# Pairs of gathered tiles prepared one place ahead of TensorE, and three biases as TensorE products

## Chip, cores and metric

The kernel runs on one core of a Trainium2 chip. The metric is device time in microseconds of one launch. TensorE, VectorE, ScalarE, GpSimd and SyncE (whose only work here is to issue loads and stores) run their own instruction streams side by side and wait for each other by semaphores.

## What is computed

For 2500 rows of width 512, after a layer norm (`xn`), the kernel adds a relational graph network and linear attention, and then a two-of-eight expert layer:

```python
# graph network: 16 relation matrices, a self matrix, 42500 messages summed by target row
H_all = einsum('rod,nd->rno', W_rel, xn) + b_rel[:, None, :]
gnn = relu(xn @ W_self.T + b_self + segment_sum(H_all[rel, tails], heads) + segment_sum(H_all[rel + R, heads], tails))
# linear attention, 8 heads, on layer_norm(xn) * gamma + beta
qkv = xm @ qkv_w.T + qkv_b
q, k = elu(q) + 1, elu(k) + 1
kv = einsum('bhnd,bhne->bhde', k, v); k_sum = sum(k, axis=2)
att = (einsum('bhnd,bhde->bhne', q, kv) / (q . k_sum + 1e-8)) @ out_w.T + out_b + xn
x = x + gnn + att
x = x + ffn(layer_norm(x))     # each row: its best two of 8 experts
```

(The reference names it with more steps; the sums are the same.)

## The kernel before

Rows lie in 20 tiles of 128. Every product of full precision is made of three fast ones: each operand is split in a high part (rounded by ScalarE, `ACT.Copy` into a float32r tile) and a low part (VectorE, operand minus high part), and `three` issues for each of the four chunks of 128 in the contraction high x high, high x low, low x high. A projection of a tile is thus 12 products of 128x512.

**GNN stage.** 17 matrices times 20 tiles are projected in order (`q`, `i`). VectorE adds the bias on the way out of PSUM (`evict`) and SyncE stores the tile to `h_heads` (first 8 relations) or `h_tails` (last 8). Messages are sorted by target row into 372 *pairs* of gathered tiles. For a pair `st`:

- GpSimd gathers two tiles of 128 rows by indirect DMA into buffer `st % 4` of `G`, once TensorE is done with pair `st - 4`. Pairs below `SH` = 186 come from `h_heads`, the others from `h_tails`, which must be complete.
- ScalarE rounds both into `spp[:, st % 2]` (`hi_pair`, L536), once the rows are there and TensorE is done with pair `st - 2`.
- VectorE builds the two one-hot matrices (`st_pre`, L1072) and makes the low parts in place of the gathered rows (L1075; `Gr` is the same memory as `G`).
- TensorE issues four products 128x512 (`pair`, L715 and L716) into one of two banks, once VectorE has made the low parts and has added pair `st - 2`.
- VectorE adds the bank to the rows that the pair belongs to (`st_add`, L1081), one or two pairs later.

The first 186 pairs are spread over the last 8 relations of the GNN stage (`pairs_of_tile`), the other 186 over the attention phase.

**Attention phase.** A hand-written schedule of `STEPS` = 44 steps, each of 8 places `s`. `stage(it)` says which tile is at which part of the work in step `it`. Every engine runs through the same steps and places in this order, each with its own instructions, and waits only by semaphores:

- A (steps 1 to 40, each tile twice): row load, normalisation on ScalarE at place 1 (L559), transposes on TensorE at place 2 (L786), gamma and beta on ScalarE at place 7 (`xm_part`, L566) and rounding (L573). The low part follows in the next step (L) on VectorE at place 0 (L1201).
- B, C (steps 2 to 22; K/V half): key projection at place 1 into bank 2, VectorE adds the bias into `kb` at place 5 (L1218), ScalarE takes exp and relu of it at place 6 (L604, L605), VectorE combines them at place 7 (L1227). Value projection at place 3; ScalarE copies it at place 7 (L619). The products of keys and values are summed in banks 5 and 6 at place 0 of the next step (L767).
- Q, U, O, V, Y (steps 22 to the end; Q half): query projection at place 1 (`psb[2]`), bias at place 5 (L1223), exp and relu at place 6 (L608, L609), combined at place 7 (L1232); queries transposed at place 3 (L798), copied by ScalarE at place 7 behind `xm_part` (L615), multiplied by the keys-values matrix at place 7 (L817), behind the transposes of the result of the tile before (L746); output projection at place 4; residual rows scaled by ScalarE at place 5 (`y_res`, L577), their bias (L1175) and the output (L1177) added by VectorE at place 0.
- In steps 1 to 16, at places 2 and 6, a product for the expert layer's bias (L760) with matrices of 1 MB that SyncE loads every second step.

`pair_of_step(it, s)` puts 4 or 5 pairs in each step from step 2 on, at places 1, 3, 5, 7 and, where there are five, 0. On every engine the pair comes **after** the other work of its place:

```python
for s in range(8):
    ...                       # the work of place s on this engine
    st = pair_of_step(it, s)
    if st is not None:
        hi_pair(st)           # ScalarE; st_pre, st_add on VectorE; pair on TensorE
```

Of the kernel before, what the change touches and what calls it, by code (L numbers as in the profile page):

```python
# [5 lines left out]
F32 = mybir.dt.float32  # L6
# [7 lines left out]
P = 128  # L14
# [13 lines left out]
NP = 2 * SH  # L28
NX = 8
# [59 lines left out]

STEPS = 44  # L90


def build(nc, x, src, dst, et, w_all, b_all, gam_col, bet_col, insT, gate, rmod, gamw, betw, out,
          hh_d, ht_d, xn_d, tab_d):
    with ExitStack() as ctx:
# [29 lines left out]
        msg = sb("msg", [P, 4 * D], I32)  # L125
        HS = sb("HS", [P, HB, D])
# [44 lines left out]
        kR, kb = xb[:, 34, :], xb[:, 35, :]  # L171
# [61 lines left out]
        def pair_bank(st):  # L233
            return psb[6 + st % 2 if st < SH else st % 2]
# [62 lines left out]
        def _(sp):  # L297
# [24 lines left out]
            for q in range(NQ):  # L322
                for i in range(NT):
                    if i == 0:
# [3 lines left out]
                        load_b(sp, ORDER[q + 1], (q + 1) % 2)  # L328
# [31 lines left out]
            def step(it, A=None, L=None, B=None, C=None, Q=None, U=None, O=None, V=None, Y=None):  # L360
# [3 lines left out]
                if it == 0:  # L364
# [156 lines left out]
        def _(act):  # L521
# [62 lines left out]
            def step(it, A=None, L=None, B=None, C=None, Q=None, U=None, O=None, V=None, Y=None):  # L584
# [10 lines left out]
                for s in range(8):  # L595
                    if s == 1 and A is not None:
# [3 lines left out]
                    if s == 5 and V is not None:  # L600
                        y_res(V)
                    if s == 6 and B is not None:
                        act.wait_ge(S("m_k2"), B + 1)
                        act.activation(kE, kb, ACT.Exp, bias=vbias[:, B:B + 1])  # L604
                        act.activation(kR, kb, ACT.Relu, bias=vbias[:, B:B + 1]).then_inc(S("m_e"), 1)  # L605
# [76 lines left out]
        def _(pe):  # L682
            def three(ps, lh, ll, rh, rl):
                for k in range(KC):
                    a = pe.matmul(ps, lh(k), rh(k), start=k == 0, stop=False)  # L685
# [53 lines left out]
            def proj(ps, s, q, name):  # L739
                three(ps, lambda k: mxh(s)[:, k * P:(k + 1) * P], lambda k: mxl(s)[:, k * P:(k + 1) * P],  # L740
                      lambda k: hi_of(q, k), lambda k: lo_of(q, k)).then_inc(S(name), 1)
# [7 lines left out]
            def o_proj(O):  # L749
                pe.wait_ge(S("o_lo"), O + 1)  # L750
                wait(pe, "m_y", O)
                proj(psb[3][:], 1, QO, "o_p")

            def step(it, A=None, L=None, B=None, C=None, Q=None, U=None, O=None, V=None, Y=None):
                for s in range(8):
                    if 1 <= it <= 16 and s in (2, 6):
                        c = 2 * (it - 1) + s // 4
# [12 lines left out]
                    if s == 1 and B is not None:  # L770
                        if B == 0:
                            pe.wait_ge(S("w_lo"), KC * (QK + 1))
                        pe.wait_ge(S("m_lo"), B + 1)
                        wait(pe, "m_k2", B)
                        proj(psb[2][:], 0, QK, "m_k")
                    if s == 1 and Q is not None:
                        if Q == 0:
                            pe.wait_ge(S("w_lo"), KC * (QQ + 1))
# [673 lines left out]
```

## Time and profile before

| | |
|---|---|
| Median of 3 runs | 2358.01 us (2349.97 to 2359.72) |
| The profiled execution | 2343.53 us, its span 2341.8 us |
| TensorE busy, of the span | 89% |
| VectorE, ScalarE, GpSimd busy | 77%, 31%, 57% |
| Mean granted TensorE clock | 0.94 of full |
| GNN stage until | about 1277 us |
| Attention phase | about 1277 to 2014 us |

The profile is one execution. Busy times of matmuls overlap, as one starts before the one ahead of it has ended, so a row's mean duration is longer than the time from start to start. In a row of a timeline the first number is the start, the second the duration, and in brackets stands how long the engine sat idle before it and what released it. Line numbers are those of the kernel before.

### The profile page before, as it was taken

How to read it: one execution, taken by the hardware profiler on the slowest of the kernel's cores; microseconds unless marked ns; L12 is line 12 of the kernel's file. 1: busy time of each engine (PE TensorE's matmuls, PEld its weight loads, DVE VectorE, ACT ScalarE, POOL GpSimd, SP SyncE). 2: the span in 40 equal slices, each digit the busy share in tenths (PEclk: the TensorE clock that was granted, in tenths of full speed). 3: DMA queues.
4: the chain of work that ended last, by engine and by line, in shares of the span. 5: the costliest groups of instructions: out<-in, count | busy, mean ns of one | idle time of the engine just before them, and what ended most of it. 6: DMA issues, size and time to landing. Idle time of an engine off the chain costs nothing. (4 is left out here: it accounts for less than half of the span.)

```text
span 2341.8 us, 29861 instructions
## 1 busy us (share of the span) xinstructions
PE 2084.8 (89%) x9564; PEld 1620.7 (69%) x9564; DVE 1812.3 (77%) x3623; ACT 733.5 (31%) x1022; POOL 1328.0 (57%) x1198
## 2 busy tenths in 40 slices
PE   5999899999999999999998888887688888558995
PEld 4878777777787887878876566666566766456871
DVE  5698988998888888888887576676688888784446
ACT  4100000000023333333332454555466655441110
POOL 1007777777367777777775465576566656103225
PEclk9999999999999999999999799998799999778995
DMA  5533322222067878877878565555565556434547
GB/s 202 177 113 114 113 91 78 90 88 73 21 208 246 247 235 247 248 243 238 249 243 208 179 208 168 172 171 149 157 185 172 179 179 157 140 126 140 165 142 243
DMA packets 175698, 398.54 MB, mean 170 GB/s; under 512 B 35368, under 2 KB 35752, under 8 KB 175544
## 3 DMA queue, kind: packets, MB, share of 16 engines
q0 software_dynamic: 77216, 218.64, 33.4%
q1 hardware_dynamic: 98328, 177.99, 21.6%
q8 instruction: 79, 1.29, 0.2%
q14 instruction: 75, 0.61, 0.1%
HBM read 283.99 MB, written 112.53 MB: 169 GB/s over the span
## 5 line engine op out<-in xcount | busy, mean ns | idle before, releaser
L685 PE MATMUL ps<-Wh,xTh 128*128 128x512 f32 x1600 | 649.1, 406 | 21.5 <-DVE Wl L289 9.8
L687 PE MATMUL ps<-Wh,xTl 128*128 128x512 f32 x1600 | 631.3, 395 | 0.0
L686 PE MATMUL ps<-Wl,xTh 128*128 128x512 f32 x1600 | 631.3, 395 | 0.0
L495 POOL DMA_INDIRECT G<-h_tails,tbl x372 | 431.9, 1161 | 298.4 <-PE ps L716 204.8
L536 ACT ACTIVATE spp<-G 128x1024 fp32r<-128x1024 f32 x372 | 391.9, 1057 | 656.4 <-PE ps L716 305.5
L495 POOL DMA_INDIRECT G<-h_heads,tbl x372 | 458.5, 1233 | 194.6 <-issue 122.2
L1075 DVE TENSOR_TENSOR Gr<-G,spp 128x1024 fp32r<-128x1024 f32 x372 | 454.4, 1222 | 141.0 <-ACT spp L536 140.6
L475 POOL DMA_INDIRECT table_scratch<-msg x333 | 332.3, 998 | 220.6 <-DVE msg L1005 119.3
L715 PE MATMUL ps<-spp,ohr 128*128 128x512 f32 x744 | 313.0, 421 | 123.1 <-DVE acc L1081 121.4
L685 PEld LDWEIGHTS ps<-Wh,xTh 128*128 128x128 f32 x1600 | 305.2, 191 | 93.0 <-DVE Wl L289 10.7
L687 PEld LDWEIGHTS ps<-Wh,xTl 128*128 128x128 f32 x1600 | 304.3, 190 | 67.3
L686 PEld LDWEIGHTS ps<-Wl,xTh 128*128 128x128 f32 x1600 | 305.1, 191 | 62.5
L1066 DVE TENSOR_TENSOR HS<-ps,brd 128x512 f32<-128x512 f32 x320 | 220.5, 689 | 136.0 <-PE ps L687 126.7
L716 PE MATMUL ps<-Gr,ohr 128*128 128x512 f32 x744 | 301.3, 405 | 0.0
L715 PEld LDWEIGHTS ps<-spp,ohr 128*128 128x128 f32 x744 | 142.9, 192 | 193.4 <-DVE Gr L1075 150.5
L1081 DVE TENSOR_TENSOR acc<-ps,acc 128x512 f32 x372 | 254.7, 685 | 9.5 <-DVE acc L1081 5.8
L285 ACT ACTIVATE Wh<-Wraw 128x512 fp32r<-128x512 f32 x80 | 49.5, 623 | 560.7 <-DMA Wraw<-in_w_all 453.3
L1072 DVE TENSOR_TENSOR ohr<-iotaf,tbl 128x256 fp32r<-128x256 f32 x372 | 157.7, 424 | 24.6 <-PE ps L716 24.3
L716 PEld LDWEIGHTS ps<-Gr,ohr 128*128 128x128 f32 x744 | 144.3, 194 | 25.7
L508 POOL DMA_INDIRECT HS<-xn_scratch,fts x47 | 45.3, 963 | 152.6 <-PE ps L891 98.7
L707 PE MATMUL ps<-G 128*128 128x372 f16 x666 | 120.8, 322 | 0.0
L1019 DVE TENSOR_SCALAR G<-G 128x128 f16<-128x128 f16 x333 | 110.5, 332 | 0.0
(263 smaller groups left out, 2423.4 us busy)
## 6 DMA issues: line engine op xcount, KB each, us to landing
h_heads<-HS SPq DMA_DIRECT2D x160, 256.0 KB, 2.0
h_tails<-HS SPq DMA_DIRECT2D x160, 256.0 KB, 3.7
Wraw<-in_w_all SPq DMA_DIRECT2D x84, 256.0 KB, 3.8
xb<-xn_scratch SPq DMA_DIRECT2D x60, 256.0 KB, 3.6
h_heads<-Wraw SPq DMA_DIRECT2D x47, 256.0 KB, 2.0
xb<-in_betw SPq DMA_DIRECT2D x8, 1024.0 KB, 7.2
G<-h_heads,tbl POOLq DMA_INDIRECT x372, 4.6
G<-h_tails,tbl POOLq DMA_INDIRECT x372, 3.9
```

Of the source, the lines that this page charges most:

```text
L475: pool.indirect_dma_start(out=tab_d, out_offset=bass.IndirectOffsetOnAxis(ap=adr[:, c:c + 1], axis=0), in_=pay[:, c, :], in_offset=None).t ...
L495: pool.indirect_dma_start(out=to, out_offset=None, in_=hh_d if st < SH else ht_d, in_offset=bass.IndirectOffsetOnAxis(ap=tbl[:, t, 0:1], a ...
L536: act.activation(spp[:, st % 2], both(G, st), ACT.Copy).then_inc(S("st_hi"), 1)
L685: a = pe.matmul(ps, lh(k), rh(k), start=k == 0, stop=False)
L686: a = pe.matmul(ps, lh(k), rl(k), start=False, stop=False)
L687: a = pe.matmul(ps, ll(k), rh(k), start=False, stop=k == KC - 1)
L715: pe.matmul(ps, ohr[:, st % 2, j, :], spp[:, st % 2, j, :], start=j == 0, stop=False)
L716: a = pe.matmul(ps, ohr[:, st % 2, j, :], Gr[:, 2 * (st % 4) + j, :], start=False, stop=j == 1)
L1066: dve.tensor_tensor(to, psb[i % HB][:], brd[:, q % 2, :], ALU.add).then_inc(S("h_ev"), 1)
L1072: dve.tensor_tensor(ohr[:, st % 2], iotaf[:].unsqueeze(1).to_broadcast([P, 2, P]), loc[:, 2 * st:2 * st + 2, 1].unsqueeze(2).to_broadcast( ...
L1075: dve.tensor_tensor(both(Gr, st), both(G, st), spp[:, st % 2].bitcast(F32), ALU.subtract).then_inc(S("st_lo"), 1)
L1081: dve.tensor_tensor(acc[:, bass.ds(col, D)], pair_bank(st)[:], acc[:, bass.ds(col, D)], ALU.add).then_inc(S("st_ad"), 1)
```

## The change

The pairs: ScalarE and VectorE take the pair of the next place (`pair_after`) at the beginning of a place, ahead of its other work; TensorE takes it where it did. VectorE adds an earlier pair before it prepares the next one, not after. The GNN stage takes 176 pairs (`SA`), the attention phase 196, from step 0 on. The key, query and output biases are loaded once as rows, split into a high and a low row, and added by a product of a 2x128 matrix of ones and the two rows, which opens the projection's sum in PSUM. Exp and relu read PSUM themselves, at place 5; the residual rows go to place 6. The expert layer's bias products move from steps 1 to 16 to steps 3 to 18. The key bias of the GNN loop's last load, the query bias's and the output bias's loads to all partitions are gone.

```diff
+SA = SH - 10
+STEPS = 44
@@ pairs_of_tile
-    at = [SH * max(0, t - first) // (last - first) for t in (n, n + 1)]
+    at = [SA * max(0, t - first) // (last - first) for t in (n, n + 1)]
@@ pair_of_step
-    first, steps = 2, 44
-    if it < first or s % 2 == 0 and s:
+    if not 0 <= it < STEPS:
         return None
-    a, b = (SH * (t - first) // (steps - first) for t in (it, it + 1))
-    n = b - a
-    at = (1, 3, 5, 7, 0)[:n]
-    order = sorted(at)
-    return SH + a + order.index(s) if s in order else None
+    a, b = ((NP - SA) * t // STEPS for t in (it, it + 1))
+    places = sorted((1, 3, 5, 7, 0, 4)[:b - a])
+    return SA + a + places.index(s) if s in places else None
+
+def pair_after(it, s):
+    return pair_of_step(it + (s + 1) // 8, (s + 1) % 8)
@@ SyncE
-                        load_b(sp, ORDER[q + 1], (q + 1) % 2)
+                        if q + 1 < NQ:
+                            load_b(sp, ORDER[q + 1], (q + 1) % 2)
@@ SyncE, step 0
+                    for j, m in enumerate((WK, WQ, WO)):
+                        sp.dma_start(HS[0:2, j, :], b_all[m:m + 1, :].to_broadcast([2, D])).then_inc(S("b_rows"), 16)
@@ SyncE, steps
-                if it % 2 == 0 and 2 <= it <= 14:
-                    load_bw(it // 2)
+                if it % 2 == 0 and 4 <= it <= 16:
+                    load_bw(it // 2 - 1)
-                if it == 22:
-                    sp.wait_ge(S("m_k2"), NT)
-                    load_b(sp, WQ, 1)
                 if it == 23:
-                    sp.wait_ge(S("kvs_ok"), 1)
-                    load_b(sp, WO, 0)
                     load_y(0)
@@ ScalarE, step
                 for s in range(8):
+                    st = pair_after(it, s)
+                    if st is not None:
+                        hi_pair(st)
...
-                    if s == 5 and V is not None:
+                    if s == 6 and V is not None:
                         y_res(V)
-                    if s == 6 and Q is not None:
-                        act.wait_ge(S("m_k2"), NT + Q + 1)
-                        act.activation(kE, kb, ACT.Exp)
-                        act.activation(kR, kb, ACT.Relu).then_inc(S("m_e"), 1)
+                    if s == 5 and Q is not None:
+                        act.wait_ge(S("m_k"), NT + Q + 1)
+                        act.wait_ge(S("m_k3"), NT + Q)
+                        act.activation(kE, psb[2][:], ACT.Exp)
+                        act.activation(kR, psb[2][:], ACT.Relu).then_inc(S("m_e"), 1)
...
-                    st = pair_of_step(it, s)
-                    if st is not None:
-                        hi_pair(st)
@@ TensorE
-            def proj(ps, s, q, name):
+            def proj(ps, s, q, name, bias=None):
+                if bias is not None:
+                    pe.matmul(ps, onr, HSr[0:2, bias, :], start=True, stop=False)
...
-                        wait(pe, "m_k2", B)
-                        proj(psb[2][:], 0, QK, "m_k")
+                        wait(pe, "m_e", B)
+                        proj(psb[2][:], 0, QK, "m_k", bias=0)
-                    if 1 <= it <= 16 and s in (2, 6):
-                        c = 2 * (it - 1) + s // 4
+                    if 3 <= it <= 18 and s in (2, 6):
+                        c = 2 * (it - 3) + s // 4
@@ VectorE
+            def bias_row(j):
+                dve.wait_ge(S("b_rows"), 48)
+                b = HS[0:2, j, :]
+                ch(dve.tensor_copy(bh, b))
+                ch(dve.tensor_tensor(bl, b, bh.bitcast(F32), ALU.subtract))
+                ch(dve.tensor_scalar(bl, bl, ident[0:2, 1:2], None, ALU.mult))
+                dve.scalar_tensor_tensor(HSr[0:2, j, :], bh.bitcast(F32), ident[0:2, 0:1], bl, ALU.mult, ALU.add).then_inc(S("b_row"), 1)
@@ VectorE, y(O)
-                ch(dve.tensor_tensor(yb, yb, brd[:, 0, :], ALU.add))
@@ VectorE, step
                 for s in range(8):
+                    st = pair_after(it, s)
+                    if st is not None:
+                        if st >= SA + 2:
+                            st_add(st - 2)
+                        st_pre(st)
                     if s == 0 and L is not None:
...
-                        dve.tensor_tensor(kb, psb[2][:], brd[:, 1, :], ALU.add).then_inc(S("m_k2"), 1)
+                    if s == 6 and 1 <= it < 4:
+                        bias_row(it - 1)
...
-                    st = pair_of_step(it, s)
-                    if st is not None:
-                        st_pre(st)
-                        if st >= SH + 2:
-                            st_add(st - 2)
```

The output projection gets `bias=2` and the query projection `bias=1` in the same way. `pair_bank` changes banks at `SA`.

## Rows read from the trace of the kernel before

**Rows 1.** Busy time by engine, granted clock and DMA share of three stretches.

```profile
core 0: us, PE busy (x) PEld busy (x) DVE busy (x) ACT busy (x) POOL busy (x), PEclk, DMA share, GB/s
1000.00:1200.00 200.00, 199.54 (x865) 161.06 (x864) 168.38 (x244) 68.92 (x70) 153.16 (x122) 1.00 0.79 241
1308.00:1634.50 326.50, 283.24 (x1237) 208.89 (x1236) 220.42 (x315) 171.54 (x260) 201.15 (x169) 0.93 0.57 174
1665.80:1969.50 303.70, 256.27 (x1268) 207.85 (x1269) 261.99 (x416) 187.16 (x289) 186.03 (x166) 0.95 0.57 172
```

**Rows 2.** Two lines that run once a step: durations, first and last start.

```profile
L1227 DVE SCALAR_TENSOR_TENSOR xb<-xb x20: 676/682/700, 1308.0 to 1634.5; 128x512 f32<-128x512 f32 x20
L1232 DVE SCALAR_TENSOR_TENSOR xb<-xb x20: 676/682/687, 1665.8 to 1969.5; 128x512 f32<-128x512 f32 x20
```

**Rows 3.** Groups of instructions, Q half: busy us, mean ns, idle before.

```profile
L1075 DVE TENSOR_TENSOR Gr<-G,spp 128x1024 fp32r<-128x1024 f32 x84 | 102.5, 1220 | 37.7 <-ACT spp L536 37.7
...
L715 PE MATMUL ps<-spp,ohr 128*128 128x512 f32 x168 | 73.3, 437 | 56.9 <-DVE acc L1081 55.3
```

**Rows 4.** The same view, K/V half.

```profile
L495 POOL DMA_INDIRECT G<-h_tails,tbl x169 | 202.8, 1200 | 125.7 <-PE ps L716 87.9 <-issue 37.8
...
L536 ACT ACTIVATE spp<-G 128x1024 fp32r<-128x1024 f32 x84 | 87.9, 1053 | 146.0 <-PE ps L716 80.1 <-DMA G<-h_tails,tbl 65.7 <-issue 0.2
```

**Rows 5.** Timeline of VectorE where the halves meet.

```profile
1663.14 0.69 DVE L1223 TENSOR_TENSOR xb<-ps,brd 128x512 f32<-128x512 f32 x1 [6.52 <-DMA brd<-in_b_all]
```

**Rows 6.** Timeline of TensorE, Q half, after an idle time.

```profile
1814.35 0.47 PE L715 MATMUL ps<-spp,ohr 128*128 128x512 f32 x1 [2.82 <-DVE acc L1081]
...
1814.94 0.63 PE L715 MATMUL ps<-spp,ohr 128*128 128x512 f32 x1
1815.37 0.63 PE L716 MATMUL ps<-Gr,ohr 128*128 128x512 f32 x1
...
1818.30 0.39 PE L685 MATMUL ps<-xTh 128*128 128x512 f32 x1
```

**Rows 7.** Timeline of TensorE, Q half: where the parts of a step start.

```profile
1819.69 0.39 PE L715 MATMUL ps<-spp,ohr 128*128 128x512 f32 x1
...
1820.62 0.60 PE L786 MATMUL ps<-ident,xb 128*128 128x128 f32 x4
...
1822.43 0.39 PE L685 MATMUL ps<-Wh,xTh 128*128 128x512 f32 x1
...
1826.10 0.60 PE L746 MATMUL ps<-ident,xb 128*128 128x128 f32 x4
...
1829.47 0.39 PE L685 MATMUL ps<-xTh 128*128 128x512 f32 x1
```

**Rows 8.** Timeline of ScalarE in the same step.

```profile
1820.87 1.06 ACT L536 ACTIVATE spp<-G 128x1024 fp32r<-128x1024 f32 x1 [3.02 <-PE ps L716]
1821.83 0.62 ACT L608 ACTIVATE xb<-xb 128x512 f32<-128x512 f32 x1
...
1822.87 1.49 ACT L566 ACTIVATE xb<-ps,bcol,gcol 128x128 f32<-128x128 f32 x4
...
1824.93 0.58 ACT L615 ACTIVATE xb<-ps 128x512 f32<-128x512 f32 x1
```

**Rows 9.** Timeline of VectorE in the same step.

```profile
1821.96 1.23 DVE L1075 TENSOR_TENSOR Gr<-G,spp 128x1024 fp32r<-128x1024 f32 x1 [0.71 <-ACT spp L536]
1823.10 0.69 DVE L1081 TENSOR_TENSOR acc<-ps,acc 128x512 f32 x1
```

**Rows 10.** Timeline of TensorE, K/V half.

```profile
1376.54 1.02 PE L760 MATMUL ps<-xb 128*8 128x512 f32 x2
1377.49 0.66 PE L786 MATMUL ps<-ident,xb 128*128 128x128 f32 x4
...
1386.07 0.38 PE L767 MATMUL ps<-xb 128*128 128x128 f32 x2
...
1387.77 0.48 PE L685 MATMUL ps<-Wh,xTh 128*128 128x512 f32 x1
```

**Rows 11.** DMA issues of the page: count, median us from issue to landing.

```profile
G<-h_tails,tbl POOLq DMA_INDIRECT x372, 3.9
```

More of the change, by code:

```diff
@@ L125, in build @@
         msg = sb("msg", [P, 4 * D], I32)
+        with nc.sbuf_tensor("HSr", [P, HB, D], F32R) as HSr:
+            pass
         HS = sb("HS", [P, HB, D])
@@ L170, in build @@
         zb, zz, xmf, kt, vt, kE = (xb[:, i, :] for i in range(6, 12))
-        kR, kb = xb[:, 34, :], xb[:, 35, :]
+        kR = xb[:, 34, :]
+        onr = xTl[0:2, 15 * D:15 * D + P]
+        bh, bl = xTl[0:2, 2 * D:3 * D], xb[0:2, 23, :]
         kvs = xb[:, 36, :].rearrange("p (k c) -> p k c", k=KC)
@@ L599, in step @@
                         o_hi(V)
-                    if s == 5 and V is not None:
+                    if s == 6 and V is not None:
                         y_res(V)
[L602 to L605, printed above, removed]
-                    if s == 6 and Q is not None:
-                        act.wait_ge(S("m_k2"), NT + Q + 1)
-                        act.activation(kE, kb, ACT.Exp)
-                        act.activation(kR, kb, ACT.Relu).then_inc(S("m_e"), 1)
+                    if s == 5 and B is not None:
+                        act.wait_ge(S("m_k"), B + 1)
+                        wait(act, "m_k3", B)
+                        act.activation(kE, psb[2][:], ACT.Exp, bias=vbias[:, B:B + 1])
+                        act.activation(kR, psb[2][:], ACT.Relu, bias=vbias[:, B:B + 1]).then_inc(S("m_e"), 1)
+                    if s == 5 and Q is not None:
[3 more added lines that the diff above has]
+                        act.activation(kR, psb[2][:], ACT.Relu).then_inc(S("m_e"), 1)
                     if s == 7 and A is not None:
@@ L682, in _, with three @@
         def _(pe):
-            def three(ps, lh, ll, rh, rl):
+            def three(ps, lh, ll, rh, rl, first=True):
                 for k in range(KC):
-                    a = pe.matmul(ps, lh(k), rh(k), start=k == 0, stop=False)
+                    a = pe.matmul(ps, lh(k), rh(k), start=first and k == 0, stop=False)
                     a = pe.matmul(ps, lh(k), rl(k), start=False, stop=False)
@@ L737, in _ @@
                         pair(st)
-            def proj(ps, s, q, name):
+            def proj(ps, s, q, name, bias=None):
+                if bias is not None:
+                    pe.matmul(ps, onr, HSr[0:2, bias, :], start=True, stop=False)
                 three(ps, lambda k: mxh(s)[:, k * P:(k + 1) * P], lambda k: mxl(s)[:, k * P:(k + 1) * P],
-                      lambda k: hi_of(q, k), lambda k: lo_of(q, k)).then_inc(S(name), 1)
+                      lambda k: hi_of(q, k), lambda k: lo_of(q, k),
+                      first=bias is None).then_inc(S(name), 1)
             def o_tr(O):
@@ L751, in o_proj @@
                 wait(pe, "m_y", O)
-                proj(psb[3][:], 1, QO, "o_p")
+                proj(psb[3][:], 1, QO, "o_p", bias=2)
             def step(it, A=None, L=None, B=None, C=None, Q=None, U=None, O=None, V=None, Y=None):
                 for s in range(8):
-                    if 1 <= it <= 16 and s in (2, 6):
-                        c = 2 * (it - 1) + s // 4
+                    if 3 <= it <= 18 and s in (2, 6):
+                        c = 2 * (it - 3) + s // 4
                         e, k = c // KC, c % KC
@@ L778, in step @@
                             pe.wait_ge(S("w_lo"), KC * (QQ + 1))
+                            pe.wait_ge(S("b_row"), 2)
                         pe.wait_ge(S("m_lo"), NT + Q + 1)
-                        pe.wait_ge(S("m_k2"), NT + Q)
-                        proj(psb[2][:], 0, QQ, "m_k")
+                        pe.wait_ge(S("m_e"), NT + Q)
+                        proj(psb[2][:], 0, QQ, "m_k", bias=1)
                     if s == 2 and A is not None:
@@ L825, in _ @@
             pe.wait_ge(S("zeros"), 1)
-            pe.wait_ge(S("st_ad"), SH)
+            pe.wait_ge(S("st_ad"), SA)
             for b in (5, 6):
@@ L1213, in step @@
                         kv_end()
-                    if s == 5 and B is not None:
-                        if B == 0:
-                            dve.wait_ge(S("b_in1"), 16 * 9)
-                        dve.wait_ge(S("m_k"), B + 1)
-                        dve.tensor_tensor(kb, psb[2][:], brd[:, 1, :], ALU.add).then_inc(S("m_k2"), 1)
-                    if s == 5 and Q is not None:
-                        if Q == 0:
-                            dve.wait_ge(S("b_in1"), 16 * 10)
-                        dve.wait_ge(S("m_k"), NT + Q + 1)
-                        dve.tensor_tensor(kb, psb[2][:], brd[:, 1, :], ALU.add).then_inc(S("m_k2"), 1)
+                    if s == 6 and 1 <= it < 4:
+                        bias_row(it - 1)
                     if s == 7 and B is not None:
```

11 lines of the change are left out of this document (6 added, 5 removed).

## Prediction

> **What bounds the kernel now.** I read the granted clock and busy shares by stage first [rows 1]. While the relations are projected, TensorE is busy 199.54 of 200 us at full clock: work taken out of that stage is worth its own length. In the attention phase no engine is full: TensorE 87% and VectorE 68% busy while keys and values are made (K/V half), TensorE 84% and VectorE 86% while queries and outputs are made (Q half). So order and waits set the time there. The instances of one VectorE instruction that runs once per step give the step [rows 2]: (1634.5 - 1308.0) / 19 = 17.18 us in the K/V half and (1969.5 - 1665.8) / 19 = 15.98 us in the Q half. The groups of the Q half [rows 3] name the waits: VectorE sat 37.7 us in front of the low parts (L1075) until ScalarE had the high part, TensorE 56.9 us in front of the pair products (L715) until VectorE had added an earlier pair. In the K/V half ScalarE waited 65.7 us for gathered rows, and a gather costs GpSimd 1.20 us and 37.8/169 = 0.22 us of issue, so 2.84 us a pair [rows 4].
>
> **What the change does, part by part.**
>
> *Fewer VectorE instructions.* 40 key or query bias adds and 20 output bias adds leave VectorE, 0.69 us each [rows 5]; TensorE gets 60 products more. None is in this trace. From below: nothing. From above: a product at the half clock, 0.43 us [rows 6]. A projection of 12 products takes 3.67 us with the pair behind it, 2.73 without [rows 7], so 0.23 each; I take 0.23 (same 512 columns). The row operand has only two partitions. The Trainium skill, "TensorE: Matmul & The Clock Gate", section "Why this matters for your kernels", says a contraction over 32 rows takes as long as one over 128; by its issue gap for 512 columns the product is estimated at 0.22 us, 0.01 from mine; a price by rows used would make it free. No row here settles it. A projection becomes 2.96.
>
> *The order in a step.* Before, ScalarE and VectorE take the pair of a place after that place's other work; now they take the next place's pair ahead of this place's work. The scratch of the high part has two buffers, so the high part of a pair waits until TensorE is done with the pair two back, and everything behind it on ScalarE waits too. Two places suffer. At place 7 the pair of the next step's place 0 (20 of 44 steps have one) now stands ahead of the normalised rows (L566), their rounding and the copy of transposed queries (L615), which TensorE needs at place 7. At place 0 the pair of place 1 stands ahead of the low part of the rows (L1201), without which place 1's projection can't start. The Trainium skill, same page, its table of specifications, calls the queues of ScalarE and VectorE strictly first in first out. The trace agrees where high parts run in program order [rows 8]. By that rule a blocked high part blocks all that follows; with a queue that let ready work pass, the stalls below would vanish (rival B).
>
> *A Q step with no place-0 pair behind it.* TensorE from the start of the query projection: 2.96, pair 0.93, two transposes and a pair 1.81, output projection 2.96, pair 0.94 [rows 7]: 9.6 us. A pair releases ScalarE 1.18 us after its start (1819.69 to 1820.87) [rows 7, 8]. The pair of place 3 starts at 4.7 and is done at 5.9; ScalarE's exponentials end at 6.3; then high part 0.96, residual rows (estimated 0.7, from 0.52 for an exponential), rows to queries 2.64 with 0.14 to reach TensorE: 10.7 us. TensorE idles 1.1. Then transposes, query products and the pair of place 7, 3.37 together [rows 7], 1.0 of it the pair: 14.05 us.
>
> *A Q step with one.* The pair of place 5 starts at 8.7, is done at 9.9. Only then high part 0.96, rows to queries 2.64 + 0.14: 13.7. TensorE idles 4.1 us. With 2.37 until the pair of place 7 starts and 1.18 until it is done: 17.2. Then high part until VectorE may go 1.09, low part 1.14 [rows 8, 9], low rows 0.7 and 0.1: the next projection starts at 20.2. After an idle time of 2.82 us the trace shows 3.4 us of products that start 0.43 apart, the granted 1.2 GHz, and then durations of 0.39 again, 2.4 GHz [rows 6]; that loses up to 1.7 us. I add 1.3 for the first idle time and none for the second: 21.5 us. Nine of the 19 intervals are such: 10 x 14.05 + 9 x 21.5 = 334 against 303.7. **+30 us.** Unslowed it is +19, with 1.7 for either idle time +49.
>
> *A K/V step.* Projection 2.96, pair 1.0, bias-weight product 0.95, transposes 0.45, projection 2.8: the pair of place 3 starts at 8.2, is done at 9.4 [rows 7, 10]. Then high part 0.96, rows, rounding and values 2.6, high part of the next place 1 1.09, low part 1.14, low rows 0.75: 15.9. With a place-0 pair, the gather for place 1 starts at 9.4, takes 2.84 on GpSimd, lands by 15.5 (3.9 from the second issue [rows 11]): 15.5 + 3.0 = 18.5. 10 x 15.9 + 9 x 18.5 = 325.5 against 326.5: **0 us**. Bounds: 7% of half clock in 283 us of products given back, -20; each step a late landing more, +20.
>
> *Ten pairs move.* The GNN stage has 176 instead of 186, four products of 0.23 each: **-9.4 us**, certain as TensorE is full there. They go to steps 0 and 1, where before nothing of pairs ran. The first projection then has nine pairs ahead; four are gathered, five come at 2.84 us behind the first landing: by this sum the first projection starts 6 us later in the phase, **+6**. Three bias rows split by VectorE in steps 1 to 3, four instructions near 0.69 each; the first lies in idle time, two delay keys and low rows: **+2.5**. SP issues three small loads more ahead of the first bias-weight load; behind them are the rows of step 1, which the pairs cover.
>
> *Loads that go.* The query bias was awaited 6.52 us by VectorE at the change of halves [rows 5], with place 5's pair behind it; it isn't loaded any more, and the half clock after it goes too: **-9**. Late next is the row load of step 22, behind a weight load on SP. The last two output tiles lose their bias add: **-1.4**.
>
> Sum: 30 + 0 - 9.4 + 6 + 2.5 - 9 - 1.4 = +19 us. The profiled execution took 2343.53 us around a span of 2341.8, so 2362; the median shown is 2358.01, 14 above it, and on that basis I predict 2377.
>
> **The rivals.** Differences under 0.5% (12 us) can't be told from none here.
> A, above: the step before a place-0 pair stretches past 20 us. 2370 to 2400, chance 0.42.
> B, faster: such a step costs only the pair's own 0.94, since relief of VectorE and early pairs decide. This needs the pair of place 5 done before ScalarE reaches the place-0 pair, that is TensorE ahead of ScalarE by more than 2 us. Q half 19 x 14.05 + 9 x 0.94 = 275 (-28); with the K/V half at -20 and -11 from the rest: 2358 - 59 = 2299. For it: the waits for VectorE in [rows 3] are 56.9 / 19 = 3 us a step. Against: program order. Chance 0.22 for all under 2346.
> C, a draw: stalls as in A at full clock (+19), clock back in the K/V half (-20), rest -11: 2346; with half of that clock 2356. Chance 0.23.
> D: as A, and both idle times fall to the half clock, and gathers, now wanted a place earlier, land late behind the 1 MB loads in the K/V half: 49 + 20 - 11: 2416. Chance 0.13. For it: the 65.7 us of [rows 4].
>
> So faster 0.22, same 0.23, slower 0.55. The range reaches from the middle of B to D: 2320 to 2415. A's own is 2366 to 2400. The products' bounds (0 to 0.43) lie inside: 60 x 0.2 = 12 us.
>
> **What would show it.** In the Q half, steps of two kinds, near 14 and over 20 us; TensorE idle about 4 us ahead of the transposes L746 with ScalarE as releaser, and 2 us ahead of a query projection with the low rows L1201 as releaser; L715 hardly waiting for VectorE; the GNN stage 9 us shorter; no wait for brd at the change of halves; VectorE's busy share in the Q half under 80%. Wrong it is if the long steps stay under 18 us: then the high parts weren't blocked where I put them.

## Result: 4.2% slower, 2453 us

The changed kernel took 2453.21 us (median of 4 runs, 2443.30 to 2461.81); the kernel before, beside it, 2353.99 (4 runs). The ratio is 1.0425, 95% interval [1.0368, 1.0482]. I had predicted 2377 with a range up to 2415: the direction holds, the size does not. The profiled run has a span of 2453.2 us at a mean granted clock of 0.905, against 2341.8 and 0.940. (The profiled execution of the kernel before is faster than its median, so the spans differ by 111.4 us where the medians differ by 99.)

Windows of the changed kernel, with the columns of [rows 1]; its K/V half runs from 1319.1 to 1688.2 and its Q half from 1708.8 to 2082.1:

```profile
1319.10:1688.20 369.10, 327.88 (x1255) 226.78 (x1255) 215.32 (x303) 170.35 (x257) 213.81 (x169) 0.85 0.52 157
1708.80:2082.10 373.30, 315.86 (x1307) 243.07 (x1308) 247.31 (x383) 184.08 (x285) 212.04 (x168) 0.81 0.48 143
```

kt, the tile of finished keys or queries, is made once per step by VectorE. Its instances answer to [rows 2]:

```profile
L1243 DVE SCALAR_TENSOR_TENSOR xb<-xb x20: 671/684/685, 1319.1 to 1688.2; 128x512 f32<-128x512 f32 x20
L1248 DVE SCALAR_TENSOR_TENSOR xb<-xb x20: 681/684/685, 1708.8 to 2082.1; 128x512 f32<-128x512 f32 x20
```

From first and last kt of either half, the 111.4 us of span divide so:

| stretch | before | after | difference | predicted |
|---|---|---|---|---|
| up to the first kt | 1308.0 | 1319.1 | +11.1 | -1 |
| K/V half (19 steps) | 326.5 | 369.1 | +42.6 | 0 |
| change of halves | 31.3 | 20.6 | -10.7 | -9 |
| Q half (19 steps) | 303.7 | 373.3 | +69.6 | +30 |
| rest | 372.3 | 371.1 | -1.2 | -1.4 |

VectorE has less to do, as meant, but only by 15 us: 247.3 instead of 262.0 in the Q half. That its busy share falls from 86% to 66% is mostly the longer half.

**What grew is TensorE's busy time.** In the K/V half it went from 283.2 to 327.9 us, and the time in which TensorE stood still stayed as it was: 43.3 us before (326.5 - 283.2), 41.2 now. In the Q half busy time went from 256.3 to 315.9 and idle time from 47.4 to 57.4. The biases are 57 products more in the two halves; the rest of the growth is products at the half clock. A mean clock of 0.81 between the levels 1 and 0.5 is 38% of 373.3 us at half, 142 us; before it was 10% of 303.7, 30 us [rows 1]. In the K/V half it is 30%, 111 us, against 14%, 46 us. If TensorE was busy in all of the 177 us more at half clock, half of them, 88 us, are lost; that is an estimate from above.

**Where the Q half waits.** The chief waits of that stretch (us in total, times, longest):

```profile
ACT spp L540 <- PE ps L722: 140.3, 38, 7.3
...
DVE acc L1093 <- PE ps L722: 117.9, 44, 7.1
...
PE ps L755 <- ACT xb L624: 33.8, 17, 3.7
...
PE ps L747 <- DVE xTl L1225: 16.4, 10, 2.3
```

The 55.3 us which TensorE waited ahead of the pair products for VectorE [rows 3] are gone. Two other waits stand there: ahead of the output's transposes (L755, L746 before) for the copy of the transposed queries (L624, L615 before), and ahead of the query projection, whose first product is now the bias (L747), for the low rows (L1225, L1201 before). Timeline of TensorE through one such place:

```profile
1844.96 0.39 PE L722 MATMUL ps<-Gr,ohr 128*128 128x512 f32 x1
1849.09 1.11 PE L755 MATMUL ps<-ident,xb 128*128 128x128 f32 x4 [3.73 <-ACT xb L624]
...
1853.27 0.77 PE L721 MATMUL ps<-spp,ohr 128*128 128x512 f32 x1
...
1855.12 0.46 PE L721 MATMUL ps<-spp,ohr 128*128 128x512 f32 x1
...
1858.38 0.57 PE L747 MATMUL ps<-HSr,xTl 2*128 2x512 f32 x1 [2.10 <-DVE xTl L1225]
...
1859.90 0.63 PE L693 MATMUL ps<-xTh,xTl 128*128 128x512 f32 x1
1860.33 0.63 PE L691 MATMUL ps<-xTh 128*128 128x512 f32 x1
...
1862.29 0.39 PE L693 MATMUL ps<-xTh,xTl 128*128 128x512 f32 x1
```

ScalarE at the same place:

```profile
1845.44 1.06 ACT L540 ACTIVATE spp<-G 128x1024 fp32r<-128x1024 f32 x1 [2.44 <-PE ps L722]
1846.40 1.49 ACT L570 ACTIVATE xb<-ps,bcol,gcol 128x128 f32<-128x128 f32 x4
...
1848.45 0.58 ACT L624 ACTIVATE xb<-ps 128x512 f32<-128x512 f32 x1
1855.41 1.06 ACT L540 ACTIVATE spp<-G 128x1024 fp32r<-128x1024 f32 x1 [6.38 <-PE ps L722]
```

VectorE:

```profile
1855.45 0.69 DVE L1093 TENSOR_TENSOR acc<-ps,acc 128x512 f32 x1 [7.10 <-PE ps L722]
...
1856.50 1.23 DVE L1087 TENSOR_TENSOR Gr<-G,spp 128x1024 fp32r<-128x1024 f32 x1
1857.64 0.69 DVE L1225 TENSOR_TENSOR xTl<-xb,xTh 128x512 fp32r<-128x512 f32 x1
```

This is a relay. ScalarE, in place 7, takes the high part of the next place-0 pair first and waits for the pair of place 5 to leave TensorE (1845.44). The rows and the query copy stand behind it, so TensorE stops for 3.73 us. Then ScalarE and VectorE, in place 0, take the pair of place 1 first and wait for the pair of place 7, which TensorE could only run after that stop (1855.4). The low rows come behind, and TensorE stops 2.10 us more. Behind both stops its 512-column products start 0.43 us apart instead of 0.23, the 1.2 GHz level of its clock. Over the whole half eight of the first kind of stop took 3.7 us each. The second kind took 1.35 us six times and 1.7 to 2.3 us four times, so the place shown has one of the longer ones.

**In the K/V half** the same relay has a victim the prediction did not name. VectorE and TensorE:

```profile
1513.64 1.22 DVE L1087 TENSOR_TENSOR Gr<-G,spp 128x1024 fp32r<-128x1024 f32 x1
1514.77 0.68 DVE L1243 SCALAR_TENSOR_TENSOR xb<-xb 128x512 f32<-128x512 f32 x1
```

```profile
1515.51 0.49 PE L776 MATMUL ps<-xb 128*128 128x128 f32 x2 [1.48 <-DVE xb L1243]
...
1519.30 0.79 PE L747 MATMUL ps<-HSr,xTl 2*128 2x512 f32 x1
1520.02 0.80 PE L691 MATMUL ps<-Wh,xTh 128*128 128x512 f32 x1
...
1524.03 0.46 PE L691 MATMUL ps<-Wh,xTh 128*128 128x512 f32 x1
```

The keys kt stand behind a pair's low part, the key-value products wait 1.48 us (9 such waits, 16.1 us, longest 4.0), and the bias product, nine products of the key projection and the pair ahead of them run at the half clock until 1524. TensorE's waits in this half, first before, then changed:

```profile
PE ps L715 <- DVE acc L1081: 43.3, 25, 3.5
```

```profile
PE ps L776 <- DVE xb L1243: 16.1, 9, 4.0
...
PE ps L721 <- DVE Gr L1087: 11.8, 18, 1.5
...
PE ps L747 <- DVE xTl L1225: 9.7, 11, 1.3
```

With 10 more waits of 3.3 us in all ahead of the key-value products the sums are alike, 43 and 41 us. But there are 48 waits instead of 25, at other places, and the mean clock is 0.85 instead of 0.93. Why the same idle time went with a lower clock is not shown.

### The profile page after: what moved, and what is told of

Its sections match the earlier page's. It is cut to its first block and busy times, and to the rows that moved or that the text cites. A ratio compares the mean times of both kernels' runs of the same rounds, so it can differ in the third digit from the quotient of the medians.

```text
span 2453.2 us, 29970 instructions
## 1 busy us (share of the span) xinstructions
PE 2197.1 (90%) x9624; PEld 1679.8 (68%) x9624; DVE 1789.2 (73%) x3576; ACT 731.4 (30%) x1022; POOL 1373.0 (56%) x1198
## 5 line engine op out<-in xcount | busy, mean ns | idle before, releaser
L691 PE MATMUL ps<-Wh,xTh 128*128 128x512 f32 x1600 | 663.2, 415 | 17.0 <-DVE Wl L295 9.9
L499 POOL DMA_INDIRECT G<-h_tails,tbl x372 | 470.9, 1266 | 346.3 <-PE ps L722 260.4
L693 PE MATMUL ps<-Wh,xTl 128*128 128x512 f32 x1600 | 641.0, 401 | 0.0
L692 PE MATMUL ps<-Wl,xTh 128*128 128x512 f32 x1600 | 640.6, 400 | 0.0
L499 POOL DMA_INDIRECT G<-h_heads,tbl x372 | 465.9, 1252 | 216.6 <-issue 119.5
L721 PE MATMUL ps<-spp,ohr 128*128 128x512 f32 x744 | 325.1, 437 | 43.8 <-DVE Gr L1087 41.7
L692 PEld LDWEIGHTS ps<-Wl,xTh 128*128 128x128 f32 x1600 | 311.4, 195 | 63.2
L722 PE MATMUL ps<-Gr,ohr 128*128 128x512 f32 x744 | 310.0, 417 | 0.0
L721 PEld LDWEIGHTS ps<-spp,ohr 128*128 128x128 f32 x744 | 152.2, 205 | 106.4 <-DVE Gr L1087 72.1
L722 PEld LDWEIGHTS ps<-Gr,ohr 128*128 128x128 f32 x744 | 151.9, 204 | 29.3
```

What stands on the lines that cost most here:

```text
L499: pool.indirect_dma_start(out=to, out_offset=None, in_=hh_d if st < SH else ht_d, in_offset=bass.IndirectOffsetOnAxis(ap=tbl[:, t, 0:1], a ...
L691: a = pe.matmul(ps, lh(k), rh(k), start=first and k == 0, stop=False)
L692: a = pe.matmul(ps, lh(k), rl(k), start=False, stop=False)
L693: a = pe.matmul(ps, ll(k), rh(k), start=False, stop=k == KC - 1)
L721: pe.matmul(ps, ohr[:, st % 2, j, :], spp[:, st % 2, j, :], start=j == 0, stop=False)
L722: a = pe.matmul(ps, ohr[:, st % 2, j, :], Gr[:, 2 * (st % 4) + j, :], start=False, stop=j == 1)
```

## Experiments

Times are medians; the ratio is to the kernel before on the same chip. Stretches are those of the table above, each from that kernel's own kt rows.

**The change in parts.** First only the biases: products as in the change, pairs as before. Then only the order: 186 pairs from step 2 and biases on VectorE as before. Then only the shift of ten pairs.

> The kernel before with the three biases as TensorE products only; pairs, their places and their order as before. Theory 1 (the order of the pairs on ScalarE and VectorE causes the loss): the products cost TensorE up to 60 x 0.42 = 25 us, 60 VectorE adds and the awaited bias load (9 us) go: 2320 to 2365 us, at or under the kernel before. Theory 2 (the two-row products cause it, by their 0.42 us from start to start and by projections that run at the half clock behind them): most of the +100 us is here, 2400 to 2450.

> The kernel before with the pairs taken one place ahead on ScalarE and VectorE only; 186 pairs from step 2 on, biases on VectorE. Theory 1: 2420 to 2480 us, with Q steps of over 20 us wherever a place-0 pair follows. Theory 2: 2340 to 2380.

> The kernel before with 176 pairs in the GNN stage and 196 from step 0 of the attention phase on (and the expert-bias products two steps later); order and biases as before. Both theories: the GNN stage 9 us shorter, the first key step up to 12 us later after it: 2340 to 2365 us. A third theory, that the moved pairs cause a good part of the +11 us until the first keys: 2365 to 2375.

Measured: 2335.1 (0.9917 [0.9888, 0.9945]), 2449.2 (1.0408 [1.0359, 1.0456]) and 2361.4 (1.0026 [1.0001, 1.0051]). So the order of the pairs alone carries a loss of the whole size: its K/V half took 370.2 us and its Q half 366.4. The biases alone gain 0.8%, and the shift costs 0.3%, at most 0.5%. (By medians the three parts add up to +87 us, where the change has +99.) The order has two parts which no run separates: pairs a place ahead, and on VectorE the addition of the earlier pair first.

**The two places mended.** The change, but at place 7 the next place-0 pair comes last on both engines, and at place 0 the low rows come first:

```
 for s in range(8):                      # VectorE; ScalarE likewise at place 7
     st = pair_after(it, s)
+    if s == 0 and L is not None: low rows
-    if st is not None:
+    if st is not None and s != 7:
         st_add(st - 2); st_pre(st)
-    if s == 0 and L is not None: low rows
     ...
+    if st is not None and s == 7:
+        st_add(st - 2); st_pre(st)
```

> The changed kernel, but at place 7 the pair of the next place 0 comes behind the other work of that place on ScalarE and VectorE, and at place 0 the low part of the rows comes ahead of the pair of place 1. Theory 1: the 3.7 us and 2.1 us idle times of TensorE in the Q half go, and the half clock behind them: 2300 to 2370 us. Theory 2: 2400 to 2450, since the products stay.

Measured: 2321.0, ratio 0.9860 [0.9812, 0.9908]: two positions in the program turn 4.2% slower into 1.4% faster. Its windows of the two halves:

```profile
1316.20:1629.20 313.00, 289.19 (x1255) 199.14 (x1255) 214.35 (x304) 169.90 (x257) 217.12 (x169) 0.97 0.60 186
1648.80:1950.00 301.20, 277.95 (x1311) 213.37 (x1312) 247.95 (x383) 184.48 (x285) 205.30 (x169) 0.94 0.59 178
```

Then each mend alone.

> The changed kernel with only one of the two mends: at place 7 the pair of the next place 0 is taken behind the rest of that place on ScalarE and VectorE; at place 0 the pair of place 1 still goes ahead of the low rows (L1225). Nothing is left out. Theory 1 (the order at places 0 and 7, with TensorE's lower clock behind each stall): the 3.7 us idle ahead of the transposes of the output goes, the idle ahead of the bias product (1.3 to 2.1 us) stays in both halves; that is the larger part of the 132 us between the changed kernel (span 2453.2) and the one with both mends (2319.7): 2345 to 2390 us. Theory 1b (the low rows matter more than place 7): over 2400.

> The changed kernel with only the other mend: at place 0 the low rows come ahead of place 1's pair on VectorE; the place-0 pair still goes ahead of place 7's own work on both engines. Nothing is left out. Theory 1: TensorE's idle ahead of the bias product goes in both halves, the 3.7 us ahead of the transposes stay: 2400 to 2430 us. Theory 1b: under 2380. If the two mends add up, the gains of this run and of mend7 against the changed kernel sum to about 132 us; if one stall hides the other, they sum to less.

| kernel | us | K/V half | Q half |
|---|---|---|---|
| changed | 2453.2 | 369.1 | 373.3 |
| place 7 mended | 2386.1 | 360.2 | 315.4 |
| place 0 mended | 2424.4 | 359.6 | 356.9 |
| both | 2321.0 | 313.0 | 301.2 |

Place 7 is worth 67 us, place 0 29, both 132. They do more than add, and the surplus lies in the K/V half: either alone gives 9 us there, both together 56. In that half either mend leaves one kind of stop in full, with place 7 mended 20.6 us ahead of the bias product, with place 0 mended 14.6 us ahead of the key-value products, and the granted clock at 0.88 and 0.86; with both it is 0.97.

**The fifth pair elsewhere.** `sorted((1, 3, 5, 7, 0, 4)[:b - a])` became `sorted((1, 3, 5, 7, 4, 0)[:b - a])`, so nothing is taken ahead at place 7.

> The changed kernel with the fifth pair of a step at place 4 in place of place 0, so nothing stands ahead of place 7's own work. Nothing is left out. Theory 1: like mend7, the wait at place 7 goes and the low rows still wait behind place 1's pair in every step: 2340 to 2400 us. Rival (the steps with five pairs are long wherever the fifth stands, because ScalarE and VectorE make each pair only when the second pair before it has left TensorE): within 10 us of the changed kernel, 2443 to 2463.

Measured: 2450.3 (1.0396 [1.0358, 1.0434]), with 356.2 us in the K/V half and 381.1 in the Q half. The rival was right: as it stood, my theory of two unlucky places falls. TensorE and ScalarE of this kernel in the Q half:

```profile
1887.11 0.63 PE L809 MATMUL ps<-ident,xb 128*128 128x128 f32 x4 [2.71 <-DVE xTl L1184]
...
1897.41 1.12 PE L755 MATMUL ps<-ident,xb 128*128 128x128 f32 x4 [3.51 <-ACT xb L624]
```

```profile
1888.76 1.06 ACT L540 ACTIVATE spp<-G 128x1024 fp32r<-128x1024 f32 x1 [3.17 <-PE ps L722]
1889.72 0.58 ACT L617 ACTIVATE xb<-ps 128x512 f32<-128x512 f32 x1
...
1893.06 1.06 ACT L540 ACTIVATE spp<-G 128x1024 fp32r<-128x1024 f32 x1 [2.27 <-issue]
...
1896.78 0.58 ACT L624 ACTIVATE xb<-ps 128x512 f32<-128x512 f32 x1
```

Now the output's low rows (L1184) stand behind the pair of place 4, a new stop of 2.71 us, and the exponentials (L617) wait behind the pair of place 5, then the rows of place 7 behind its own pair: the query copy is late again. Any place's own work that stands behind a pair taken ahead waits until the second pair before has left TensorE.

**The clock apart from the stops.** Throwaway products, `matmul(ps2, w[:, 0:P], w, start=True, stop=True)`, ahead of the three waits: 5 ahead of the low rows in every step, 5 ahead of kt and 14 ahead of the output's transposes in steps with a place-0 pair.

> The changed kernel with throwaway products on TensorE ahead of its three stalls (5 of 512 columns ahead of the waits for the low rows and for kt in steps with a place-0 pair, 14 ahead of the transposes of the output in such steps), into the bank of the key and query projection, which is free then. No output changes. The stalls stay as they are; TensorE is busy in most of them. Theory 1: the lower clock behind the stalls is most of what they cost. TensorE stood at half clock for about 109 us of the K and V half and 119 us of the Q half against 39 and 43 before (from the mean clocks 0.86, 0.83, 0.94, 0.93), which is some 70 us of slowed work: clock over 0.93 and 2380 to 2415 us. Rival (the stalls themselves and the queues of ScalarE and VectorE set the step, and the slow clock only fills time that is waited for anyway): no faster than 2445, although the clock rises.

Measured: 2402.4 (1.0191 [1.0153, 1.0230]), mean clock 0.946; K/V half 339.8, Q half 347.3. TensorE where it stood still in the changed kernel:

```profile
1850.36 3.36 PE L754 MATMUL ps<-xTh 128*128 128x512 f32 x14
1854.26 0.66 PE L759 MATMUL ps<-ident,xb 128*128 128x128 f32 x4 [0.54 <-ACT xb L624]
...
1856.46 0.48 PE L721 MATMUL ps<-spp,ohr 128*128 128x512 f32 x1
```

The work behind the wait is released no earlier: from the last pair product ahead of it (1850.13, 1844.96 in the changed kernel) to the transposes it is 4.13 us in both. But from the transposes to the pair of place 7 it is 2.20 us instead of 4.18. So about half of the 99 us lost, 51 us, came back with the clock. The split is rough. The clock is now above that of the kernel before in the K/V half (0.98 against 0.93), and the filling costs time of its own where no stop is (5 products at 0.23 us are 1.2 us a step), so the half clock may have cost more than 51. The rest is the stops and what they delay.

**What a pair taken ahead waits for.** Three buffers for spp and ohr, with the addition of the second pair before moved behind the place's own work (the two were not separated); then the same without the gathers; then the changed kernel and the kernel before without them.

```
-wait(act, "st_pe", st - 1); act.activation(spp[:, st % 2], ...)
+wait(act, "st_pe", st - 2); act.activation(spb(st), ...)     # third buffer
-for st in range(NP):       # GpSimd's gathers
+for st in range(SH):       # in the three kernels without them
```

> The changed kernel with its own order at places 0 and 7 and its two-row products, but three buffers for a pair's upper half (spp) and for its one-hots (ohr) in place of two, and the addition of the second pair before behind the work of the place instead of ahead of it. So a pair taken a place ahead waits for the third pair before. Nothing is left out. Theory 1c, formed after the run with the fifth pair at place 4 (2450): the loss is not the place but the wait of a pair taken ahead for the second pair before, at which ScalarE and VectorE stand in line with their own place's work behind them, until TensorE has gone on. By it these waits go and with them the stalls: 2290 to 2340 us. Rival (the work of a pair itself, 1.06 us on ScalarE and 1.6 us on VectorE, ahead of the place's own work is what makes it late, or the gathers): over 2400 us.

> The kernel with three buffers (three_bufs, 2401.8) without the gathers of the second set of 186 pairs: GpSimd issues none of them, ScalarE and VectorE take what lies in those tiles already. What is left out: the output lacks the right rows of these pairs. Theory 1d: once the wait for the second pair before is gone, what holds a pair taken a place ahead, and the place's own work behind it, is the arrival of its gathers, which wait for the fourth pair before and come two by two (waits of ScalarE for them 116 us of the K and V half and 93 us of the Q half in that run). Then the stalls go: under 2320 us. Rival (the 1.06 us and 1.6 us of a pair's own work ahead of the place's work are the delay): 2370 us or more.

> The changed kernel, two buffers, without the gathers of the second set of 186 pairs. What is left out: the output lacks the right rows of these pairs. It separates the two waits of a pair taken a place ahead. If the wait for the second pair before is a cause of its own (Theory 1c), TensorE still stands about 3 us ahead of the output's transposes and the time stays well above that of three buffers without gathers (2249): 2330 to 2410 us. If the gathers were the whole cause: 2250 to 2275 us.

> The kernel before, without the same gathers. What is left out: the output lacks the right rows of these pairs. It is the measure for the two others: how much the gathers held back the old order. ScalarE waited 70 us for them in the K and V half of the kernel with biases alone, and VectorE's work, half behind TensorE's, sets the Q half: 2290 to 2330 us. If it gains as much as three buffers did (2402 to 2249, 153 us), the gathers hold every order alike and say nothing about this change: about 2200.

| kernel | with gathers | without |
|---|---|---|
| before | 2349.6 | 2316.5 |
| changed, two buffers | 2453.2 | 2452.8 |
| changed, three buffers | 2401.8 | 2249.3 |

The kernels without gathers compute wrong rows for these pairs. Two expectations missed: three buffers alone stayed at 2401.8, far above 2290 to 2340, and the changed kernel without gathers gained nothing where 2330 to 2410 was expected. With two buffers the gathers are worth nothing to the changed kernel: the wait for the second pair before decides alone. In the run without them the stop at L755 is the same to a tenth:

```profile
PE ps L755 <- ACT xb L624: 33.8, 17, 3.7
```

With three buffers ScalarE's wait for TensorE falls from 140.3 to 48.3 us in the Q half (6.7 of it for the third buffer), and its wait for the gathers, which themselves wait for the fourth pair before, rises from 6.9 to 99.3. Waits of the three-buffer kernel in its Q half (spp are the first two buffers, Wh the third):

```profile
ACT spp L557 <- DMA G<-h_tails,tbl: 61.2, 27, 4.5
...
PE ps L772 <- ACT xb L641: 44.1, 16, 4.8
...
ACT spp L557 <- PE ps L739: 41.6, 9, 5.4
...
ACT Wh L557 <- DMA G<-h_tails,tbl: 38.1, 16, 4.3
```

So the stop ahead of the output's transposes stays (44.1 us, 33.8 with two buffers), now behind the gathers: the Q half takes 358.9 us, the K/V half 323.3.

Without them the order of the change runs in 2249. So a pair's own work on ScalarE and VectorE ahead of the place's work is not what made it late, and the order is not bad in itself: it asks for pairs earlier than two buffers and then four gathered tiles can supply, and makes ScalarE and VectorE stand in line for them. The kernel before gains 33 us without gathers, so 153 is not what any order gains. The 67 us between 2316.5 and 2249.3 are not the order's alone: the faster kernel also has the bias products (18 us in bias_only) and the third buffer, and the old order with three buffers was not run.

**The bias product.** All 128 rows instead of two, only the first two not zero, on the kernel with both mends.

> The kernel with both mends (two_mended, 2321.0), with the bias product over all 128 rows in place of two: the bias row is split on all partitions, of which only the first two are not zero. Nothing is left out. In the trace of the changed kernel a two-row product puts 0.62 us into TensorE's row: 1.31 us from the start of the last pair product to the third projection product (1879.26 to 1880.57) against 0.69 us in the kernel before (1804.69 less 1803.99 is 0.70). Theory 2 (the change between a product of two rows and one of 128 is what costs, not the 512 columns): 0.23 us each instead of 0.62, 60 times, up to 23 us: 2298 to 2312 us. Rival (the cost is another stationary operand or another accumulation, whatever its rows): 2318 to 2324.

Starts of the products around it, first in the changed kernel, then with 128 rows:

```profile
1840.65 0.40 PE L722 MATMUL ps<-Gr,ohr 128*128 128x512 f32 x1
1840.98 0.49 PE L747 MATMUL ps<-HSr,xTl 2*128 2x512 f32 x1
1841.40 0.50 PE L691 MATMUL ps<-Wh,xTh 128*128 128x512 f32 x1
1841.74 0.39 PE L692 MATMUL ps<-Wl,xTh 128*128 128x512 f32 x1
```

```profile
1858.51 0.40 PE L724 MATMUL ps<-Gr,ohr 128*128 128x512 f32 x1
1858.74 0.40 PE L749 MATMUL ps<-HSr,xTl 128*128 128x512 f32 x1
1858.97 0.39 PE L693 MATMUL ps<-Wh,xTh 128*128 128x512 f32 x1
1859.20 0.39 PE L694 MATMUL ps<-Wl,xTh 128*128 128x512 f32 x1
```

From the product ahead to the one after next it is 1.09 us with two rows and 0.69 with 128, where without a bias product it would be 0.46. So the product adds 0.63 us with two rows and 0.23 with 128. The product of two rows starts late, holds TensorE 0.42 us, and delays the one after it. The end follows less than expected (2298 to 2312): 2317.3 (0.9847 [0.9828, 0.9866]) against 2321.0 (0.9860), whose intervals overlap. In the Q half TensorE's wait for the query copy grew from 17.6 to 23.0 us.

**Better than both.** One kernel takes pairs ahead, mended, in the K/V half and in their own place in the Q half, with 186 pairs from step 2; then with 128-row bias products; another has full_rows with three buffers.

> The kernel before with biases as products, 186 pairs in the attention phase from its step 2, pairs one place ahead with both mends up to step 21 (the K and V half), and in their own place from step 22 (the Q half). Nothing is left out. From the traces: the phase's first kt at 1309.5 as with biases alone, the K and V half 313.0 us as with both mends (against 324.9), the change of halves 20 to 24 us, the Q half 292.9 us as with biases alone (against 301.2): 2307 to 2316 us if the halves stand for themselves. If the ahead order needs the pairs from step 0: 2320 or more.

> The kernel of the run mixed (pairs ahead with both mends in the K and V half, in their own place in the Q half, 2319.75) with the bias product over all 128 rows. Nothing is left out. By the rows of full_rows (0.23 us for each product instead of 0.62, TensorE's row) the K and V half comes from 317 to about 309 us and the Q half, where two of them stand in a step, from 296 to 281 to 290: 2296 to 2310 us. If the saving is lost in waits again as it mostly was in full_rows (2317.3 against 2321.0): 2312 to 2320.

> The kernel of full_rows (2317.3) with three buffers and the addition behind the place's work, as in three_bufs. Nothing is left out. If the wait for the second pair before still costs in the mended order: 2290 to 2310 us. If the gathers bound both (Theory 1d), within 6 us of full_rows: 2311 to 2323.

Measured: 2319.8 (0.9848 [0.9825, 0.9871]), 2305.3 (0.9795 [0.9772, 0.9817]) and 2304.1 (0.9799 [0.9770, 0.9827]). The first is above the 2307 to 2316 that its halves should have given (first kt at 1315.4, not 1309.5; K/V half 317.2, not 313.0; Q half 296.1, not 292.9). Here the 128 rows are worth 0.5%; why more than in full_rows is not shown. The third buffer gives about as much on top of full_rows. The last two are about 2.0% faster than the kernel before and 6% faster than the changed one.

## Why the prediction missed

- **Mechanism of the Q half: held.** Idle times of 3.7 us (predicted 4.1) and 1.35 to 2.3 us (2.2 by the prediction's times) stand at the places named, with the releasers named. VectorE is at 66%, but that sign proves little: its 247.3 us of work in a half as long as before would be 81%. The Trainium skill's strict order of the queues of ScalarE and VectorE ("TensorE: Matmul & The Clock Gate", table of specifications) agrees: no ready instruction passed the blocked one in the rows above, and rival B, which needed that or a TensorE further ahead, is out.
- **Its size: +30 predicted, +69.6 measured; the half clock was mis-sized.** Take a step from one query's bias product to the next. Of the 18 such steps from 1713.35 to 2070.24, nine are long and took 22.4 to 24.8 us, 210.1 in all, where I had 21.5: +17. Nine are short and took 14.0 to 17.8 us, 146.8 in all, where I had 14.05: +20. The only short step without the half clock took 14.03:

```profile
1913.45 0.49 PE L747 MATMUL ps<-HSr,xTl 2*128 2x512 f32 x1
...
1924.18 0.66 PE L755 MATMUL ps<-ident,xb 128*128 128x128 f32 x4 [0.25 <-ACT xb L624]
...
1927.48 0.49 PE L747 MATMUL ps<-HSr,xTl 2*128 2x512 f32 x1
```

  So its sum was right, though by luck in part: two bias products of 0.63 us used up the idle time of 1.1 us that I had put there, of which 0.25 was left. The +20 of the other short steps is the half clock behind the second stop, which I put at nothing without a reason: bias product and projection take 4.84 us (1858.38 to 1863.22) instead of 3.28 (1834.86 to 1838.14). In the long step from 1834.86 to 1858.38, 23.5 us, the half clock behind the first stop costs 4.18 - 2.37 = 1.8 us up to the pair of place 7 and 1.0 in that pair (2.14 us until it releases ScalarE, not 1.18), together 2.8 and not 1.3; the bias products add 0.7 there. My own bound "with 1.7 for either idle time +49" was nearer than the value I chose.
- **K/V step: 0 predicted, +42.6 measured; this step failed.** I let the low rows and the gathers set the step and added their times in a row at full clock. I left out that kt stands on VectorE behind the place-0 pair, so that TensorE stops ahead of the key-value products and then again ahead of the key projection (16.1 and 9.7 us), and that the clock, 0.93 before, would fall (0.85) rather than rise. TensorE's idle time in all did not grow, so the clock is the larger part. I had listed what stands behind the place-0 pair on ScalarE, but not the same list for VectorE. The mends show it: with both, the half takes 313.0 us at a clock of 0.97.
- **Start of the phase: -1 predicted, +11.1 measured.** Fewer pairs in the GNN stage brought more than 9.4: its last eviction started at 1258.3 instead of 1274.8, 16.5 us earlier. But from there to the first key projection it is 44.9 us against 24.9, and from that to kt 15.9 against 8.3. These 28 us stand where I had 6 and 2.5. The single changes divide the net 11: the order alone has its first kt at 1315.6 (+7.6), the biases alone at 1309.5 (+1.5), the shift alone at 1310.5 (+2.5, with its last eviction 15.2 us earlier). So the shift gives back its whole gain in the GNN stage, and the order, which I had at nothing there, is the rest.
- **Bias product: 0.23 predicted, 0.63 measured.** The Trainium skill, "TensorE: Matmul & The Clock Gate", section "Why this matters for your kernels", takes a single product of 32 rows to last as long as one of 128. Here one of two rows among products of 128 added 0.63 us, against 0.23 with 128 rows, and the measurement decides. Even so the products pay as against VectorE's additions: the Q half of bias_only took 292.9 us instead of 303.7.
- **Change of halves, end:** -10.7 and -1.2 against -9 and -1.4.
- **The range.** Rival D, 2416, was closest, with 49 for the Q half; its +20 for the K/V half named late gathers, and after_nog shows that they had next to no part in it: 366.5 us in that half without them, 369.1 with them. The range ended at D because I had no case in which both halves fell into the relay. The direction came out by the Q half alone.

## What to carry over

When work is taken one place ahead on an in-order engine, write down for every engine what then stands behind it and which event, how many buffers back, it waits for: at two places, taking it behind the own work of the stage instead of ahead decided the sign here (2453 or 2321 us, 2354 before), one more buffer took off 51 us, and a gain on a less busy engine says nothing. After the buffers, look at what fills them: three buffers without faster gathers gave back only half of the loss. And price a stop of TensorE with the half clock that follows it: filling the stops gave back half of the loss, though at the place shown the wait ended no earlier.

## What was not expected of the hardware

- A fp32r product of two rows between products of 128 rows adds 0.63 us to TensorE's time, against 0.23 when it is filled up with zeros to 128 rows.
- Filling TensorE's stops with 5 or 14 products that nobody reads made the kernel 51 us faster (2453.2 to 2402.4), with no other work changed.
- With a stop of 3.7 us and one of 1.35 to 2.3 us in about every second step, TensorE was at its half clock for 38% of the Q half. In the K/V half the same idle time as before, 41 us, in twice as many waits, went with 30% instead of 14%.
